# A decoder layer: when the weight sums are read, what the sum's copy waits for, where the queries' low parts stand, and who makes the third product

**Profile.** The page is one execution under the profiler, slowest core; times in us unless marked ns, Lnnn a source line. Parts: engine busy times, 40 slices in busy tenths (PEclk is TensorE's granted clock), DMA queues, the critical chain, the costliest instruction groups (busy, mean ns, idle before and its releaser), DMA issues.

```text
span 290.1 us, 4134 instructions
## 1 busy us (share of the span) xinstructions
PE 274.6 (95%) x1468; PEld 199.2 (69%) x1480; DVE 207.9 (72%) x471; ACT 153.3 (53%) x243; POOL 102.0 (35%) x74
## 2 busy tenths in 40 slices
PE   7999997999999999999989999999998889999986
PEld 7689996999998595446447558647767447655444
DVE  2777779968977596613699788789784878645763
ACT  1566299812657241415445954754765553744761
POOL 1107550003002000004224684495197490733630
PEclk9999998899999999999999999999999999999999
DMA  6999990059039992538463043551836210001002
GB/s 242 390 375 421 316 402 33 1 197 377 6 84 372 334 293 86 199 108 270 137 200 108 1 139 130 179 141 18 277 115 226 81 47 0 0 0 38 1 1 75
DMA packets 23412, 46.58 MB, mean 161 GB/s; under 512 B 1355, under 2 KB 9803, under 8 KB 22367
## 3 DMA queue, kind: packets, MB, share of 16 engines
q1 hardware_dynamic: 23390, 46.31, 46.9%
HBM read 44.66 MB, written 1.64 MB: 160 GB/s over the span
## 4 chain that ended last, share of the span: by engine, by line
PE 40%; DVE 10%; POOL 4%; issue 4%; DMA 4%; ACT 3%; DVEq 0%; ACTq 0%
PE bank L887 11%; PE bank L631 4%; DMA wx_raw<-in_WxvT 4%; PE bank L633 4%; PE bank L632 4%; PE bank L830 3%; POOL ctx_lo L584 3%; PE bank L948 2%; PE psS L796 2%; PE psS L631 2%; PE psS L632 2%; PE psS L633 2%; PE bank L936 1%; PE psS L887 1%; POOL ctxT_lo L575 1%
## 5 line engine op out<-in xcount | busy, mean ns | idle before, releaser
L575 POOL TENSOR_TENSOR ctxT_lo<-ctxT_raw,ctxT_hi 128x1448 fp32r<-128x1448 f32 (+1 forms) x10 | 33.2, 3322 | 52.7 <-ACT ctxT_hi L1159 52.7
L584 POOL TENSOR_TENSOR ctx_lo<-ctx_raw,ctx_hi 128x1536 fp32r<-128x1536 f32 (+2 forms) x14 | 34.6, 2497 | 12.2 <-ACT ctx_hi L1166 12.2
L631 PE MATMUL bank<-hT_hi,w_lo 128*128 128x384 f32 (+1 forms) x64 | 23.3, 364 | 1.9 <-DVE wtot L1462 1.9
L887 PE MATMUL bank<-w_gate,h3T 128*128 128x512 bf16 x84 | 22.1, 379 | 2.2 <-ACT x L1232 1.2
L887 PE MATMUL bank<-w_up,h3T 128*128 128x512 bf16 x86 | 22.6, 379 | 0.1
L633 PE MATMUL bank<-hT_hi,w_hi 128*128 128x384 f32 (+1 forms) x64 | 22.6, 352 | 0.0
L632 PE MATMUL bank<-hT_lo,w_hi 128*128 128x384 f32 (+1 forms) x64 | 22.5, 352 | 0.0
L560 POOL TENSOR_SCALAR veps<-mv 128x3 f32<-128x3 f32 (+1 forms) x4 | 2.1, 518 | 52.6 <-DVE mv L1385 52.6
L568 POOL TENSOR_TENSOR w_lo<-w_raw,w_hi 128x512 fp32r<-128x512 f32 x9 | 12.4, 1403 | 19.6 <-ACT w_hi L1099 19.6
L1214 ACT ACTIVATE tt<-bank,col 128x512 f32<-128x512 f32 x17 | 11.6, 684 | 13.4 <-PE bank L887 12.7
L948 PE MATMUL bank<-w_down,hidT 128*128 128x512 bf16 x74 | 17.4, 379 | 0.8 <-ACT hidT L1259 0.5
(11 more groups left out here) (236 smaller groups left out, 777.9 us busy)
## 6 DMA issues: line engine op xcount, KB each, us to landing
ctx_raw<-in_ctx_rows SPq DMA_DIRECT2D x7, 1280.0 KB
ctxT_raw<-in_ctx_cols SPq DMA_DIRECT2D x7, 724.0 KB, 4.7
ctxT_raw<-in_ctx_cols SPq DMA_DIRECT2D x7, 720.0 KB, 9.2
raw<-in_w_gateT SPq DMA_DIRECT2D x1, 4096.0 KB, 20.7
raw<-in_w_downT SPq DMA_DIRECT2D x1, 4096.0 KB, 15.1
w_down<-in_w_upT SPq DMA_DIRECT2D x2, 1024.0 KB, 20.6
raw_rest<-in_w_upT SPq DMA_DIRECT2D x2, 1024.0 KB, 24.2
x<-in_x SPq DMA_DIRECT2D x2, 768.0 KB, 8.0
```

Of the source, the lines that this page charges most:

```text
L575: pool.tensor_tensor(ctxT_lo[:, :, t0:t1], ctxT_raw[:, :, t0:t1], as_f32(ctxT_hi[:, :, t0:t1]), ALU.subtract).then_inc(ctxT_ready[hf], 1)
L584: pool.tensor_tensor(ctx_lo[par][0:r, j0:j1, :], ctx_raw[par][0:r, j0:j1, :], as_f32(ctx_hi[0:r, j0:j1, :]), ALU.subtract).then_inc(ctx_re ...
L631: pe.matmul(dst, w_lo, x_hi, start=start, stop=False)
L887: mm = pe.matmul(gu_bank(f, c)[i][0:n, :], h3T[f % 2][:, k, 0:n], w[:, k, c * 512:(c + 1) * 512], start=(k == 0), stop=(k == KD - 1))
```

**Timings so far.**

| what | value |
| --- | --- |
| time, median of 3 runs | 291.47 us (290.21 to 291.66) |
| the profiled execution's own time | 291.95 us |
| its span | 290.1 us |
| TensorE busy | 274.6 us (95%) |
| VectorE busy | 207.9 us (72%) |
| ScalarE busy | 153.3 us (53%) |
| GpSimd busy | 102.0 us (35%) |
| VectorE busy from 49 to 60 us | 10.7 of 11.0 us |
| VectorE busy from 60 to 100 us, by tens | 7.2, 9.0, 8.0 and 6.0 us |
| mean granted clock of TensorE | 0.994 |

**Computes.**

```python
x = x + _L0_attn_ref(_layernorm(x), Wg, bg, Wv, bv, Wd, bd)
x = x + _L0_xattn_ref(_layernorm(x), ctx, ctx, mask, Wq, Wk, Wv)
x = x + _L0_ffn_ref(_layernorm(x), w_gate, w_up, w_down)

# recurrence
x_scan = sigmoid(g) * tanh(v);  a = 0.001 + 0.998 * sigmoid(d);  h = a_t * h + x_t
# feed-forward
def _weight_quant(w):
    scale = 1.0 / clip(mean(abs(w)), 1e-05)
    return clip(round(w * scale), -1.0, 1.0) / scale
def _act_quant(x):
    scale = 127.0 / clip(max(abs(x), axis=-1), 1e-05)
    return clip(round(x * scale), -128.0, 127.0) / scale
gate = silu(bitlinear(x, w_gate)); up = bitlinear(x, w_up); out = bitlinear(gate * up, w_down)
```

**Patch.** The read of a weight's sum is a function of its own and stands ahead of the scan of piece 2 (first weight) and piece 4 (second weight). The copy of `x2` waits for the result that last read the buffer that it writes, and not for the result two tiles back. `q_lo(4)` stands behind two hidden chunks of tile 0. The third product of the last tile is VectorE's, not GpSimd's, and its copy of up on ScalarE is gone.

```diff
-        BY_POOL = [(NT - 2, 0), (NT - 2, 1), (NT - 2, 2), (NT - 2, 3), (NT - 1, 0), (NT - 1, 1), (NT - 1, 2)]
+        BY_POOL = [(NT - 2, 0), (NT - 2, 1), (NT - 2, 2), (NT - 2, 3), (NT - 1, 0), (NT - 1, 1)]
...
             turn_hid(last, 1, psT)
-            pe.wait_ge(up_copied, 7)
+            pe.wait_ge(hid_ready, NC * f + 1)
             down_last((bank[5], bank[2]))
...
                 act.wait_ge(q3_ready, f + 1)
-                if f >= 2:
-                    act.wait_ge(res_ready, f - 1)
+                if f >= SMALL:
+                    act.wait_ge(res_ready, (2, 1, 4, 5)[f - SMALL])
...
-            for c in range(NC - 1):
+            for c in range(NC - 2):
                 silu_gate(last, c, last % 2)
                 copy_up(NC + c)
+            silu_gate(last, NC - 2, last % 2)
             copy_hid(f, 0, psY)
...
-            def weight_scale(m):
+            def weight_sum(m):
                 dve.wait_ge(wall_ready, m + 1)
                 dve.tensor_reduce(wtot[:, m:m + 1], wall[m], AX.X, ALU.add).then_inc(wstep, 1)
+
+            def weight_scale(m):
                 dve.wait_ge(wstep, 3 * m + 1)
...
                 if j == 4:
+                    weight_sum(1)
                     weight_scale(1)
+                if j == 2:
+                    weight_sum(0)
                 sru_scan(j)
...
+            def last_product(c):
+                f, n = NT - 1, ROWS[NT - 1]
+                hc = hid_last[0:n, c * 512:(c + 1) * 512]
+                dve.wait_ge(pg_ready, NC * f + c + 1)
+                dve.wait_ge(up_mm, NC * f + c + 1)
+                dve.tensor_tensor(hc, hc, gu_bank(f, c)[1][0:n, :], ALU.mult).then_inc(hid_ready, 1)
+
+            def last_product_max(c):
+                n = ROWS[NT - 1]
+                dve.wait_ge(hid_ready, NC * (NT - 2) + c - NC + 3)
+                dve.tensor_reduce(hm4_last[0:n, c:c + 1], hid_last[0:n, c * 512:(c + 1) * 512], AX.X, ALU.max,
+                                  apply_absolute_value=True).then_inc(max_last_ready, 1)
...
             softmax_max(3, 0)
-            q_lo(4)
             hidden(0, 0)
             y_lo(2, 0)
             hidden(0, 1)
             y_lo(2, 1)
+            q_lo(4)
             hidden(0, 2)
...
             last_max(4)
+            last_product(NC - 2)
             last_max(5)
-            c, n = NC - 1, ROWS[last]
-            hc = hid_last[0:n, c * 512:(c + 1) * 512]
-            dve.wait_ge(pg_ready, NC * last + c + 1)
-            dve.wait_ge(up_mm, NC * last + c + 1)
-            dve.tensor_tensor(hc, hc, gu_bank(last, c)[1][0:n, :], ALU.mult).then_inc(hid_ready, 1)
-            last_max(6)
-            dve.wait_ge(hid_ready, NC * f + 1)
-            dve.tensor_reduce(hm4_last[0:n, c:c + 1], hc, AX.X, ALU.max, apply_absolute_value=True).then_inc(max_last_ready, 1)
+            last_product_max(NC - 2)
+            last_product(NC - 1)
+            last_product_max(NC - 1)
             hidden_scale(last, last % 2)
```

More of the change, by code:

```diff
@@ L1832, in _ @@
             weight_round(1, 3)
+            weight_sum(2)
             weight_scale(2)
@@ L1890, in _ @@
             last_max(4)
+            last_product(NC - 2)
             last_max(5)
-            c, n = NC - 1, ROWS[last]
-            hc = hid_last[0:n, c * 512:(c + 1) * 512]
-            dve.wait_ge(pg_ready, NC * last + c + 1)
-            dve.wait_ge(up_mm, NC * last + c + 1)
-            dve.tensor_tensor(hc, hc, gu_bank(last, c)[1][0:n, :], ALU.mult).then_inc(hid_ready, 1)
-            last_max(6)
-            dve.wait_ge(hid_ready, NC * f + 1)
-            dve.tensor_reduce(hm4_last[0:n, c:c + 1], hc, AX.X, ALU.max, apply_absolute_value=True).then_inc(max_last_ready, 1)
+            last_product_max(NC - 2)
+            last_product(NC - 1)
+            last_product_max(NC - 1)
+            n = ROWS[last]
             hidden_scale(last, last % 2)
```

**Outcome.** Faster: a run takes 1.4% less time than it did.

The changed kernel takes 286.86 us (median of 4 runs, 286.51 to 286.92), the kernel before 290.84 us (4 runs, 289.60 to 291.66). The ratio is 0.9864, 95% interval 0.9822 to 0.9906: 4.0 us less. The profiled execution of the changed kernel took 286.92 us, its span is 285.1 us. Between the two spans lie 5.0 us and not 4.0, because the profiled execution of before was one of its slower ones (291.95 us).

A forecast was written before the change was run, and what follows sets the result against it. The prediction took TensorE to bound the kernel, so gains are waits taken from it; 2.8 + 1.2 + 0.4 + 0.6 = 5.0 us, less a little for a transfer wait, gave 286.8 us, range 284.8 to 289.4.

The forecast's parts named there:

- The half clock: Behind the wait for the first weight's sum: TensorE ran 10 matmuls in 3.3 us at half clock, another 1.6 us.
- the 3.5 us of wait and half clock: First weight's sum, read before the third scan: 3.5 us, of which VectorE, almost full 49 to 60 us, leaves 2.8 us.
- The way to a slower kernel that was named: Scans: TensorE starves anew at half clock; last tiles: GpSimd's and VectorE's new order collides; 293 us; chance of slower 0.04.
- The copy of the fifth tile's sum: Tile f = 4: copy loses an unneeded wait, gate products start 1.2 us earlier, bank 3's result still in time.
- Moving the queries' low parts: First hidden chunk: low parts run while GpSimd is idle; TensorE loses its 0.7 us wait, VectorE ends later, 0.4 us stays.
- The end, where one maximum of 0.68 us leaves VectorE's chain: Ahead of the last scale: TensorE waits 0.7 us for VectorE's chain, which loses a 0.68 us maximum; gain 0.6 us.
- the four terms: Whole kernel: first sum's read 2.8, fifth tile's copy 1.2, low parts 0.4, end 0.6; together 5.0 us.
- a later stage that would wait for a transfer: Unnamed later stage: waits for a transfer instead, taking a little off the 5.0 us; no size given.

**Why the prediction was right.**

**The main cause.** The largest part of the gain in the traces, 2.6 of 4.9 us, is the first weight's sum, read ahead of the scan. Before, TensorE waited 1.9 us for a 0.13 us operation that stood behind a scan, and then ran at half clock from 49 to 52.3 us. With that read moved alone, the kernel took 288.84 us against 291.07 us. With the other three parts alone (the copy of the sum, the queries' low parts, the third product) and the read put back behind the scan, it took 288.36 us; VectorE's last result in its profiled execution came 2.23 us earlier than before, with none of it from the scans. The read is the largest part only where the clock falls: the two executions of the kernel before that kept full clock took 289.9 us in the mean, 1.1 us above the read moved alone, and 2.7 us above the mean of the two such executions with the other three parts (287.2 us).

**The half clock was forecast as 1.6 us on top of the wait.** It held for the executions in which the clock falls. With the wait for the sum kept and TensorE given eight matmuls in it that nobody reads, the granted clock stayed at 1.00 (2.4 GHz) instead of 0.50 (1.2 GHz), and the scans behind it started 1.56 us earlier; the kernel took 289.56 us. So more of the scans' 2.6 us comes from the clock than from the wait; the 1.0 us left for the wait fits the 1.1 us that the read moved alone saved against full-clock executions. What TensorE did before the clock fell: it stood idle for 1.9 us, after being busy for all 3.0 us from 44 to 47 us. The Trainium skill, TensorE: Matmul & The Clock Gate, "Part 1: The HAM clock gate", describes a gate with these two levels that is set by how busy the engine has been; the runs agree, as the kernel with its wait filled kept a clock of at least 0.999 in five of five executions.

**VectorE, almost full from 49 to 60 us, was forecast to hold back part of the 3.5 us of wait and half clock and leave 2.8 us.** The mechanism was right, the size a little too large: 2.58 us was left. VectorE holds back at two places. TensorE waits 0.64 us for its sum into x, which leaves TensorE 2.74 us ahead at the second weight's sum; and VectorE reads that sum only at 60.17 us, straight behind its roundings of the gate weight. With three small operations of VectorE shifted behind its sums into x, TensorE's lead grew to 3.17 us and the scans did not move. With the rounding of a quarter of the gate weight (1.9 us) left out as well, they led by 3.17 us. The way to a slower kernel that was named, TensorE starving at a new place and dropping to half clock again, was taken only as far as the new wait: the clock stayed at 1.00 behind its 0.64 us.

**The copy of the fifth tile's sum, for which TensorE waited 1.2 us, was forecast to give back all of that, 1.2 us.** It gave 1.36 us, in the changed kernel and with the read of the weight's sum put back. The first gate product before:

```profile
232.82 1.02 PE L887 MATMUL bank<-w_gate,h3T 128*128 128x512 bf16 x4 [1.20 <-ACT x L1232]
```

The timeline of the changed kernel shows why nothing ate it:

```profile
227.51 0.58 ACT L1234 ACTIVATE x<-bank 128x512 f32<-128x512 f32 x1
...
228.10 0.74 DVE L1800 SCALAR_TENSOR_TENSOR res<-bank,col,x_far 128x512 f32<-128x512 f32 x1
228.32 1.03 PE L887 MATMUL bank<-w_gate,h3T 128*128 128x512 bf16 x4
...
228.76 0.73 DVE L1800 SCALAR_TENSOR_TENSOR res<-bank,col,x 32x512 f32<-32x512 f32 x1
...
230.04 1.03 PE L887 MATMUL bank<-w_gate,h3T 128*128 128x512 bf16 x4
```

The copy now starts at 227.51 us, before the result two tiles back (228.10 us), instead of behind it, and the gate products start at 228.32 us without a wait. The second chunk of the gate, which needs the bank that the small tile's result reads, starts at 230.04 us, and that result is done at 229.49 us (228.76 + 0.73).

**Moving the queries' low parts was forecast as 0.4 us**, less than TensorE's wait of 0.7 us, as VectorE sets the end of that stretch. The lead grew by 0.50 us there, and by 0.51 us without the earlier read; the read alone, which left the low parts in place, had won 0.18 us there. The operation takes 0.56 us once GpSimd is idle instead of 3.23 us beside it, but VectorE then waits 1.66 and 0.30 us for ScalarE's tanh at the two hidden chunks ahead of it, which takes back most of the difference. GpSimd's subtraction of before ended at 147.04 us (143.80 + 3.24) and the low parts at 147.48 us, 0.44 us later. The Trainium skill, SBUF — State Buffer, "Who interferes with whom", says that a VectorE instruction with two SBUF inputs and a GpSimd instruction that reads SBUF exclude each other, and the later one blocks until the first is done. Both inputs are in SBUF here, and the two ends agree with that.

**The end, where one maximum of 0.68 us leaves VectorE's chain, was forecast as 0.6 us and gave 0.42 us; in proportion it is the term that was mis-sized most.** From the start of the last product to the last rounding before, 2.80 us passed (278.50 to 281.30); now it is 2.38 us (274.00 to 276.38). The product and the last maximum before:

```profile
278.50 0.69 DVE L1896 TENSOR_TENSOR hid_last<-hid_last,psS 128x512 f32<-128x512 f32 x1 [1.20 <-PE psS L887]
...
279.70 0.68 DVE L1899 TENSOR_REDUCE col<-hid_last 128x1 f32<-128x512 f32 x1
```

The timeline of VectorE at the end of the changed kernel:

```profile
272.78 0.67 DVE L1750 TENSOR_REDUCE col<-hid_last 128x1 f32<-128x512 f32 x1
...
274.00 0.69 DVE L1745 TENSOR_TENSOR hid_last<-hid_last,psS 128x512 f32<-128x512 f32 x1 [0.56 <-PE psS L887]
...
274.73 0.69 DVE L1750 TENSOR_REDUCE col<-hid_last 128x1 f32<-128x512 f32 x1
275.45 0.16 DVE L1760 TENSOR_REDUCE col<-col 128x1 f32<-128x4 f32 x1
```

Before, the other chunk's maximum started 0.61 us after the product (279.11 less 278.50), and the last maximum 0.59 us behind that (279.70). Independent operations overlap by some 0.1 us. Now the last maximum needs the product's own result and starts 0.73 us after it. So the operation that was taken away had cost 0.47 us of chain there (1.20 less 0.73), not its own 0.68 us.

**The sum** of the four terms was forecast as 5.0 us, less a little for a later stage that would wait for a transfer. VectorE's last result is 4.92 us earlier in the trace, and at none of the places compared was any of the lead lost, so the deduction stood for nothing that happened. The medians differ by 4.0 us only. The forecast of 286.8 us started from 291.47 us, the median of three executions, and four give 290.84 us; and its terms were read from an execution of 291.95 us in which the clock had fallen. Where the clock falls, the kernel before takes 291.3 us in the mean and the change saves 4.5 us; in the two executions in which it did not, 3.1 us. So the mechanism was right, but that the time came out within 0.1 us of the forecast is in part luck.

**What to carry to other kernels.**

- Price a wait of TensorE together with the clock behind it: look at the granted clock of the next few microseconds, and count matmuls there against a full-clock stretch.
- A tiny read that frees a bank belongs ahead of the long operation it stands behind, above all where its engine is idle just then. Then look at which engine becomes the later one: its idle time in the stretch, here 2.42 us, was close to all that was won, 2.58 us.
- Taking an independent operation out of a chain saves its start-to-start distance less the new gap of the dependent pair, not its duration: here 0.47 us for an operation of 0.68 us.

**What the runs showed of the hardware.**

The mean clocks say that the same program falls to the half clock in some executions and not in others. Of eight executions of the kernel before that ran beside the experiments on one chip, six had a mean granted clock of 0.994 and took 290.69 to 292.07 us (mean 291.3), and two had 1.0 and took 289.69 and 290.10 us; one on another chip had 0.994 and took 291.26 us. Of four of the kernel with the read put back, two had 0.994 (289.38 and 289.22 us) and two 1.0 (286.98 and 287.50 us). A mean of 0.994 is what a stretch of 3.3 us at 0.50 makes of 290 us (0.5 x 3.3 / 290 = 0.006). All fifteen executions of the kernels without the idle wait or with it filled, the changed one among them, had at least 0.999, and the spreads of the three that were timed in several executions (changed, read moved alone, wait filled) were 0.4, 0.3 and 0.8 us instead of 2.4 us.

So this kernel's clock falls behind its wait in one execution and not in the next, and most of its scatter goes with that. The wait of 1.9 us itself is seen only in two profiled executions, both with the fall; that it was as long in the others is not shown. Against the two full-clock executions of before (mean 289.9 us) the read moved alone saves 1.1 us, against the six others 2.5 us. Two executions are few, and what tips an execution one way or the other was not found.
